# Tokens of the last two batch pairs from three sums for two patches, with differences of x

## The diff under test

Blocks of 8 time steps are numbered; patch n holds blocks n and n + 1. For an even n, both patches n and n + 1 hold block n + 1. With the first 8 taps A and the last 8 B, patch n is (A + B) x[n+1] + A (x[n] - x[n+1]) and patch n + 1 is (A + B) x[n+1] + B (x[n+2] - x[n+1]). So two patches need three sums of 8 taps. Pairs 2 and 3 are computed so: `both_patches` (with `a_sum`), `odd_patches` (with `x_dif`, which lies in `x1_t`) and `even_patches` (with x changed in place), 8 sets of 4 matmuls each. VectorE makes all odd differences and half of the even ones, GpSimd the other half; ScalarE copies the shared sums to SBUF, VectorE adds them to the own sums, and GpSimd copies the result to the other 64 partitions. Pairs 0 and 1 stay as they were. Around that, the root of the second norm's variances goes earlier on ScalarE, its reciprocal is cut in two halves, the second one behind `output_weights`, the expert weights are prepared at `m == 2`, state and token rows of pairs 2 and 3 are placed later, and some tiles move in SBUF.

```diff
+PLAIN = 2
+NU = 2 * PLAIN
...
-            return 6 if u == NU - 1 else (2, 4)[u % 2]
+            return (2, 4)[u % 2]
+        SHARED = 2
+        def pair_bank(p):
+            return 4 if p == PLAIN else 6
+        def blocks(p, f, n):
+            return x_sb[:, p % 2, f, n, :]
+        even = [slice(0, 8, 2), slice(8, 16, 2)]
+        odd = [slice(1, 8, 2), slice(9, 16, 2)]
+        x_dif = x1_t[:, :, :].rearrange("p a t -> p (a t)").rearrange("p (f i q) -> p f i q", f=2, i=NPATCH // 2)
+        def pair_tokens(p, j, half, dst):
+            return s_t[ROWS[dst], 2 * p + j, :].rearrange("p (v n) -> p n v", n=NPATCH)[
+                :, 8 * half:8 * half + 8, :].rearrange("p (i e) v -> p e i v", e=2)
...
+            def even_differences(p):
+                for half in range(2):
+                    pool.wait_ge(odd_dif, 5 * (p - PLAIN) + (1, 3)[half])
+                    nc.gpsimd.tensor_tensor(blocks(p, 0, even[half]), blocks(p, 0, even[half]), blocks(p, 0, odd[half]),
+                                            ALU.subtract).then_inc(even_dif_pool, 1)
+                pool.wait_ge(even_dif_pool, 2 * (p - PLAIN) + 2)
+            def copy_tokens(p):
+                for j in range(2):
+                    for half in range(2):
+                        pool.wait_ge(t_add, 4 * (p - PLAIN) + 2 * j + half + 1)
+                        nc.gpsimd.tensor_copy(s_t[ROWS[1 - half], 2 * p + j, :].rearrange("p (v n) -> p v n", n=NPATCH)[
+                                                  :, :, 8 * half:8 * half + 8],
+                                              s_t[ROWS[half], 2 * p + j, :].rearrange("p (v n) -> p v n", n=NPATCH)[
+                                                  :, :, 8 * half:8 * half + 8]).then_inc(t_copy, 1)
+                        pool.wait_ge(t_copy, 4 * (p - PLAIN) + 2 * j + half + 1)
+            even_differences(2)
             add_states(0)
+            even_differences(3)
             add_states(1)
...
+            copy_tokens(2)
-            pool.wait_ge(tok_mm, 2 * NU)
+            pool.wait_ge(even_mm, 2 * (PAIRS - PLAIN))
...
+            copy_tokens(3)
+            def expert_weights():
+                pool.wait_ge(w1_loaded, 16)
...
+                pool.wait_ge(w2_ready, 1)
...
+            def shared_sums(p):
+                for j in range(2):
+                    act.wait_ge(both_mm, 2 * (p - PLAIN) + j + 1)
+                    nc.scalar.activation(m_sb[:, p - PLAIN, j, :], bank[SHARED + j][:, 0:GT], ACT.Copy).then_inc(both_done, 1)
             tokens(0)
             tokens(1)
             tokens(2)
+            act.wait_ge(bc_loaded, 48)
+            act.wait_ge(fills, 2)
+            nc.scalar.activation(s2_bc[:, :, :], s2_bc[:, :, :], ACT.Sqrt, bias=eps_bn[:, :]).then_inc(s2_sqrt, 1)
             queries(0, 0)
             tokens(3)
             queries(0, 1)
-            act.wait_ge(bc_loaded, 48)
-            act.wait_ge(fills, 2)
-            nc.scalar.activation(s2_bc[:, :, :], s2_bc[:, :, :], ACT.Sqrt, bias=eps_bn[:, :]).then_inc(s2_sqrt, 1)
-            tokens(4)
+            shared_sums(2)
             act.wait_ge(par_done, 1)
             act.wait_ge(fills, 2)
             for n in range(2):
                 last = nc.scalar.activation(bn_tmp[:, n, :], par[:, 5 * n + 4, :], ACT.Sqrt, bias=eps_bn[:, :])
             last.then_inc(bn_sqrt, 1)
-            for u in range(5, NU):
-                tokens(u)
+            shared_sums(3)
...
+            def odd_differences(p, half):
+                done = 5 * (p - PLAIN)
+                if p > PLAIN:
+                    dve.wait_ge(odd_mm, p - PLAIN)
+                n = 4 if half == 0 else 3
+                for f in range(2):
+                    dve.wait_ge(x_loaded[p % 2][half][f], 32)
+                    nc.vector.tensor_tensor(x_dif[:, f, 4 * half:4 * half + n, :],
+                                            blocks(p, f, slice(8 * half + 2, 8 * half + 2 * n + 1, 2)),
+                                            blocks(p, f, slice(8 * half + 1, 8 * half + 2 * n, 2)),
+                                            ALU.subtract).then_inc(odd_dif, 1)
+                if half == 1:
+                    end = blocks(p, 1, NPATCH - 1)[:, (STRIDE // 2 - 1) * V:]
+                    nc.vector.tensor_tensor(x_dif[:, :, NPATCH // 2 - 1, :].rearrange("p f (s v) -> p f s v", v=V),
+                                            end.unsqueeze(1).unsqueeze(1).broadcast_to((128, 2, STRIDE // 2, V)),
+                                            x_sb[:, p % 2, :, NPATCH - 1, :].rearrange("p f (s v) -> p f s v", v=V),
+                                            ALU.subtract).then_inc(odd_dif, 1)
+            def even_differences(p):
+                dve.wait_ge(odd_dif, 5 * (p - PLAIN) + 4)
+                for half in range(2):
+                    nc.vector.tensor_tensor(blocks(p, 1, even[half]), blocks(p, 1, even[half]), blocks(p, 1, odd[half]),
+                                            ALU.subtract).then_inc(even_dif_dve, 1)
+            def add_shared(p, j):
+                dve.wait_ge(even_mm, 2 * (p - PLAIN) + j + 1)
+                dve.wait_ge(both_done, 2 * (p - PLAIN) + j + 1)
+                for half in range(2):
+                    own = bank[pair_bank(p) + j][ROWS[half], :].rearrange("p (e i v) -> p e i v", e=2, v=V)
+                    both = m_sb[ROWS[half], p - PLAIN, j, :].rearrange("p (i v) -> p i v", v=V)
+                    nc.vector.tensor_tensor(pair_tokens(p, j, half, half), own, both.unsqueeze(1).broadcast_to((64, 2, 4, V)),
+                                            ALU.add).then_inc(t_add, 1)
...
+            def reciprocal_roots(half):
+                dve.wait_ge(s2_sqrt, 1)
+                at = slice(EP * half, EP * half + EP)
+                nc.vector.reciprocal(s2_bc[:, at, :], s2_bc[:, at, :]).then_inc(s2_rec, 1)
             tokens(0)
+            nc.vector.tensor_tensor(a_sum[:, :, :], a_w[:, 0:STRIDE, :], a_w[:, STRIDE:PATCH, :],
+                                    ALU.add).then_inc(a_sum_done, 1)
             tokens(1)
             tokens(2)
             token_rows(0)
+            reciprocal_roots(0)
+            odd_differences(2, 0)
             tokens(3)
-            tokens(4)
+            odd_differences(2, 1)
+            even_differences(2)
             states(0)
             token_rows(1)
             dve.wait_ge(par_mm, 1)
             nc.vector.tensor_copy(par[:, :, :].rearrange("p n e -> p (n e)"),
                                   bank[par_bank][:, 0:NPAR * EP]).then_inc(par_done, 1)
-            dve.wait_ge(s2_sqrt, 1)
-            nc.vector.reciprocal(s2_bc[:, :, :], s2_bc[:, :, :]).then_inc(s2_rec, 1)
-            tokens(5)
...
             dve.wait_ge(e_mm, 1)
             for var in range(2):
                 last = nc.vector.tensor_copy(e_c[:, var, :, :].rearrange("p h d -> p (h d)"), bank[q_bank[var]][:, 0:GT])
             last.then_inc(e_done, 1)
             states(1)
-            token_rows(2)
-            tokens(6)
+            odd_differences(3, 0)
+            odd_differences(3, 1)
+            even_differences(3)
+            add_shared(2, 0)
+            add_shared(2, 1)
+            norm_parameters()
             mask_scores(0, 0)
-            tokens(7)
+            add_shared(3, 0)
...
                 mask_scores(m, 1)
+                if m == 0:
+                    add_shared(3, 1)
+                if m == 1:
+                    states(2)
+                    token_rows(3)
                 if m >= 1:
                     sum_rows(m - 1)
-                if m + 2 < NG:
+                if 1 <= m < NG - 2:
                     states(m + 2)
-                if m == 0:
-                    token_rows(3)
...
                 if m == 0:
+                    token_rows(2)
                     output_weights()
+                    reciprocal_roots(1)
...
+            def both_patches(p):
+                pe.wait_ge(a_sum_done, 1)
+                if p == PLAIN:
+                    pe.wait_ge(t_act, 3)
+                    pe.wait_ge(t_dve, 3)
+                else:
+                    pe.wait_ge(both_done, 2 * (p - PLAIN))
+                for f in range(2):
+                    for half in range(2):
+                        pe.wait_ge(x_loaded[p % 2][half][f], 32)
+                for t, (f, s) in enumerate(TAPS):
+                    for j in range(2):
+                        for half in range(2):
+                            last = mm(bank[SHARED + j][ROWS[half], 0:GT].rearrange("p (i v) -> p i v", v=V),
+                                      a_sum[ROWS[j], t, :], input_steps(p)[ROWS[j], f, s, odd[half], :], start=(t == 0))
+                        if t == STRIDE - 1:
+                            last.then_inc(both_mm, 1)
+            def odd_patches(p):
+                if p == PLAIN:
+                    pe.wait_ge(t_act, 4)
+                    pe.wait_ge(t_dve, 4)
+                else:
+                    pe.wait_ge(state_done, 2)
```

(130 more changed lines are left out.)

## What the kernel has to compute

```python
def _L0_tok_ref(x, W):                       # x (8, 64, 128, 64)
    xp = jnp.pad(x, ((0, 0), (0, 0), (0, 8), (0, 0)), mode='edge')
    idx = jnp.arange(16)[:, None] * 8 + jnp.arange(16)[None, :]
    patches = jnp.transpose(xp[:, :, idx, :], (0, 4, 2, 3, 1))
    xf = jnp.fft.rfft(patches, axis=-2, norm='ortho')
    x_emb = jnp.concatenate([xf.real, xf.imag], ...) @ W.T     # flattened over frequency and channel
    return x_emb.reshape(B, V * N, -1)                         # (8, 1024, 64)
def _L0_attn_ref(s, Q, E):
    qs = einsum('bti,hij->bhtj', s, Q)
    Omega = einsum('bhtj,buj->bhtu', qs, s) * tril
    return einsum('bhtu,bhui->bti', Omega, einsum('hij,buj->bhui', E, s))
h = _L0_tok_ref(x, W)
h = layernorm(h + _L0_attn_ref(h, Q, E))
h = layernorm(h + ffn(h))       # 8 experts, gates from the mean over the batches
```

## Baseline

| | before |
|---|---|
| median of 3 runs | 323.06 us (320.99 to 324.06) |
| the profiled execution's time | 320.71 us |
| its span in the profile | 318.8 us |
| busy TensorE, VectorE, ScalarE, GpSimd | 311.4, 209.1, 164.0, 57.3 us |
| granted TensorE clock | 0.996 |
| HBM read, written | 20.73 MB, 2.13 MB |

### One profiled run, no edit

One profiled execution on the slowest core, in us unless ns is written; L12 is line 12 of the kernel. 1 busy time (PEld: TensorE's weight loads), 2 busy tenths in 40 slices (PEclk: granted clock), 3 DMA queues, 4 the chain that ended last, 5 costly groups with the idle time before them and its releaser, 6 DMA issues.

```text
span 318.8 us, 12313 instructions
## 1 busy us (share of the span) xinstructions
PE 311.4 (98%) x5397; PEld 244.1 (77%) x5397; DVE 209.1 (66%) x365; ACT 164.0 (51%) x299; POOL 57.3 (18%) x131
## 2 busy tenths in 40 slices
PE   8999999999999999999999999899999999999994
PEld 6688998876999888898878898697554655677752
DVE  2144338637576677666686677546898768787885
ACT  3044473345644564544544845455748658556731
POOL 0000002404222333221332212200401101100100
PEclk9999999999999999999999999999999999999998
DMA  7999992010000000000000004100000051110112
GB/s 283 377 365 411 368 415 102 3 36 2 4 2 2 5 2 2 6 2 2 2 4 2 4 2 118 22 2 2 2 2 0 3 144 59 34 35 2 35 35 66
DMA packets 7913, 23.64 MB, mean 74 GB/s; under 512 B 1525, under 2 KB 4125, under 8 KB 6837
## 3 DMA queue, kind: packets, MB, share of 16 engines
q1 hardware_dynamic: 6820, 21.72, 18.8%
q10 hardware_dynamic: 1040, 1.14, 1.1%
HBM read 20.73 MB, written 2.13 MB: 72 GB/s over the span
## 4 chain that ended last, share of the span: by engine, by line
PE 96%; DVE 2%; issue 1%; ACT 1%
PE bank L840 96%; DVE o_sb L591 1%; DVE o_ln L832 0%; ACT w_t L398 0%; ACT h L421 0%; PE bank L1308 0%; DVE warm L527 0%; DVE o_ln L780 0%; DVE y_sb L814 0%; ACT sqf L517 0%; DVE rstd L829 0%; ACT ex L426 0%; DVE var L824 0%; DVE rstd L775 0%; PE bank L1082 0%
## 5 line engine op out<-in xcount | busy, mean ns | idle before, releaser
L840 PE MATMUL bank<-x_sb,a_w 64*64 64x256 f32 (+1 forms) x1024 | 57.2, 371 | 0.0
L398 ACT ACTIVATE w_t<-bank 128x512 f32<-128x512 f32 x63 | 34.3, 595 | 43.1 <-PE bank L840 43.1
L840 PEld LDWEIGHTS bank<-x_sb,a_w 64*64 64x64 f32 x1024 | 46.7, 133 | 8.2 <-issue 0.3
L749 DVE SCALAR_TENSOR_TENSOR h2w<-bank,nb,w_bc 128x512 f32<-128x512 f32 x64 | 44.8, 745 | 7.9 <-PE bank L840 7.4
L591 DVE TENSOR_TENSOR o_sb<-bank,dup 128x512 f32<-128x512 f32 x64 | 41.1, 683 | 9.4 <-PE bank L840 9.1
L840 PE MATMUL bank<-h,w_s 64*64 64x512 f32 x256 | 39.0, 595 | 0.3 <-ACT h L421 0.3
L544 DVE COPY s_t<-bank 64x256 f32<-64x256 f32 x32 | 19.4, 606 | 29.9 <-PE bank L840 29.6
L373 ACT ACTIVATE s_t<-bank 64x256 f32<-64x256 f32 x32 | 19.8, 618 | 37.1 <-PE bank L840 36.8
L840 PE MATMUL bank<-x_t,w_s 64*64 64x512 f32 x256 | 38.3, 592 | 0.0
L285 POOL TENSOR_TENSOR g_sb<-g_sb,st_sb 128x64 f32<-128x64 f32 x60 | 19.2, 320 | 105.1 <-DVE st_sb L563 38.9
L421 ACT ACTIVATE h<-bank,scb 128x512 f32<-128x512 f32 x32 | 24.9, 777 | 25.2 <-PE bank L840 25.1
(11 more groups left out here) (119 smaller groups left out, 407.6 us busy)
## 6 DMA issues: line engine op xcount, KB each, us to landing
x_sb<-in_x SPq DMA_DIRECT2D x8, 1152.0 KB, 9.3
x_sb<-in_x SPq DMA_DIRECT2D x8, 896.0 KB, 14.3
w_bc<-w_dram SPq DMA_DIRECT2D x4, 512.0 KB, 6.9
result<-o_ln SPq DMA_DIRECT2D x7, 256.0 KB, 2.2
wg<-in_L_tok_W SPq DMA_DIRECT2D x1, 306.0 KB
e_nat<-in_L_attn_E ACTq DMA_DIRECT2D x2, 128.0 KB, 12.4
g_bc<-in_L_ffn_g ACTq DMA_DIRECT2D x1, 256.0 KB, 15.5
s_bc<-in_L_ffn_v ACTq DMA_DIRECT2D x1, 256.0 KB, 18.1
```

The lines of the kernel that those rows point to most:

```text
L398: nc.scalar.activation(dst, bank[w_bank[j]][:, :].rearrange("p (k h t) -> p k h t", k=2, h=HP), ACT.Copy).then_inc(w_done, 1)
L749: nc.vector.scalar_tensor_tensor(h2w[:, n % 2, j, ep, :], bank[z2_bank(s, j)][:, :], nb2[:, ep:ep + 1], w_bc[:, ep, cols], ALU.max, ALU.mu ...
L840: return nc.tensor.matmul(o, lhs_t, rhs, start=start, stop=stop, skip_group_check=True)
```

## Expected

The prediction took TensorE to bound the token stage: 6.6 us of matmuls removed, some 4.4 waited away, 2.2 left, so 323.1 less 2.2 gives 320.9 us, range 317.2 to 323.9.

## Timing with the edit

The kernel now needs 1.5% more time.

The changed kernel takes 327.38 us (median of 4 runs, 325.50 to 327.60), the kernel before 322.02 us in the same comparison (4 runs, 320.85 to 324.06). The ratio is 1.015 with a 95% interval of 1.0089 to 1.0211: it is slower, by about 1.5%. The predicted time was 320.9 us.

What follows compares the result with a forecast made beforehand.

Steps and rivals of the forecast that it cites:

- the price of the differences on VectorE: VectorE's differences of a pair: 0.65 us per 512 elements, estimated 1.2 for 1,024, so 7.3 us for a pair.
- about 4 us of idle time: TensorE waiting for the work added on VectorE, GpSimd and ScalarE: some 4.4 of the 6.6 us removed are waited away.
- What was removed: Token matmuls on TensorE: 8 of 32 sets dropped in each of two pairs, 16 in all, 6.6 us.
- The copy of the parameters behind the first pair's differences: On VectorE, after the first pair's even differences end near 49.2 us: this copy ends near 50.2 us.
- a reciprocal: VectorE's half reciprocal of the root, half of 3.34 us, ahead of the differences: ends near 39.5 us.
- The root's wait for br: ScalarE's root waits for br until 37.1 us; query banks come free at 38.9, not 37.0; TensorE idles about 2 us.
- The load of ScalarE's function table: On ScalarE at the moved root: 1.3 us more if the table load goes behind the wait, part of the slower case.
- 2.2 us were predicted to stay of 6.6: Net gain of the whole kernel: 6.6 us removed on TensorE, some 4.4 waited away, 2.2 left.
- The prediction's sentence on the slower side: Table load behind the wait and differences at 2 us each: VectorE's chain grows some 5 us, 326 us; slower by over 1%: 0.16.

## Afterwards

### Why the prediction was wrong

Predicted were 320.9 us (317.2 to 323.9) against a measured 327.38, and a small gain where there was a loss of 1.5%.

**The main cause of the slowdown is a step that the prediction left out: VectorE and GpSimd, given float32 differences of SBUF data at the same time, hold each other up.** The step that failed is the price of the differences on VectorE: 7.3 us for a pair, with no term for GpSimd's operations beside them, and no wait of TensorE for the second pair's. Each pair's last odd difference took 2.83 us on VectorE beside GpSimd's subtraction and 0.68 us without it, and TensorE stood 2.51 us for the first pair's and 2.83 us for the second's. With GpSimd's operations placed behind VectorE's, and nothing else changed, the kernel took 322.89 us, 1.0023 of before; with those operations reduced to 8 elements it took 321.18, 0.9964 of before. The change itself took 327.38, 1.015 of before. The Trainium skill, SBUF — State Buffer, section "SBUF: two separate sides", describes the pair of ports that VectorE and GpSimd share as "an **exclusive lock**, not a bandwidth split", taken for a whole instruction by a VectorE operation with two SBUF inputs or by one of GpSimd that reads SBUF. The trace agrees: the VectorE operation ended 0.54 us after the end of GpSimd's in both pairs, and copies from PSUM beside a GpSimd operation took 2.46 us, no more than before.

**The clock was missing from the sum.** It was at 1.00 throughout the rows of before, and the prediction, which foresaw about 4 us of idle time, gave the idle time no second price. Behind the first wait the granted clock was 0.61 and 0.54 for 4 us, and 64 records took 5.37 us, not 3.69: with TensorE kept busy in the wait they took 3.69, and the first row sums of the attention came about 1.5 us earlier. Not every gap had this price: behind the second wait, 2.83 us, and behind two gaps of 1.6 us in the kernel without GpSimd's differences, the clock was 1.00.

**What was removed was sized right.** The page after has 640 token records with the old weights on x, 128 with the summed weights and 128 on the odd differences, 896 in place of 1,024: 128 fewer, which is one unit, or 6.6 us.

**VectorE's own prices were right, but one kind of operation was left out.** 1.2 us was predicted for 1,024 elements and 1.22 was measured for one alone; a pair takes 7.15 us without GpSimd beside it (4.12 + 0.68 + 2.35; 7.3 predicted). That had some luck in it, because the price was read from an addition with one input in PSUM, which says nothing of two SBUF inputs. The additions of the shared sum, 64x512 into a strided output, took 1.02 us each and had no term. No wait of TensorE ends on them directly, but they are 2% of the changed kernel's chain of waits, ahead of the masked scores. The copy of the parameters behind the first pair's differences, predicted at 50.2 us, came at 50.29, and that is luck: 2.15 us of collision stood against a reciprocal that ended 1.4 us earlier than predicted, as ScalarE didn't wait for br in this late start. Without GpSimd's differences, in an early start, it came at 49.30.

**The root's wait for br was right for early starts.** The prediction let the root of the variances, moved ahead of the query copies on ScalarE, wait for the load of the small tensor br until 37.1 us, with 2 us of idle time on TensorE for the query copies. With GpSimd's differences left out and an early start, ScalarE waited 4.08 us for br and TensorE 1.6 for the copies; in the profiled execution of the change, which began 2.8 us later, it waited for neither. With root and reciprocal back in later places beside the new order of GpSimd the kernel took 318.94 us, 0.9930 of before, some 3 us less than with the order alone; that this gain is the wait for br is argued, as no trace of that kernel shows an early start. The load of ScalarE's function table, which the prediction took to be either ahead of the wait or behind it, was ahead (31.46, the root at 36.82).

**Without the collision there is a net gain, but a smaller one.** 2.2 us were predicted to stay of 6.6. The kernel without GpSimd's differences, whose tokens are wrong, took 0.9964 of before, 1.2 us less (0.1 to 2.2), and the one that does all the work with GpSimd behind VectorE gained nothing (1.0023). The first had 1.7 us less span than before, 0.4 of it from an earlier start. Its waits of TensorE sum to 1.6 + 1.6 + 1.1 + 0.3 + 0.3 = 4.9 us, against 4.4 predicted to be waited away; the 1.1, for the token rows, was not foreseen. The prediction's sentence on the slower side (326 us, at 2 us for each difference) came nearer to the time; beside GpSimd the seven differences of the second pair took 1.67 us each on average (6.25 + 2.82 + 2.60), but what made them so was not in it.

**The accounts of the two profiled executions close.** From the span before, 318.8: 2.5 for the later start, less 6.6 removed, plus 7.0 of waits between 28 and 100 us less the 0.3 of before, plus 1.7 for the slow records, gives 323.1; the span was 323.6. So in this pair of executions 2.5 of the 4.8 us are the later start, which isn't the change's. The clean comparison is that with GpSimd moved behind VectorE, which began the tokens as late (10.69 us, and 10.79 in the change) and had 4.8 us less span.

What stays open: why the other executions of the change were 2 us longer than the profiled one. Their mean clock was 0.986 to 0.989 and not 0.991; they have no trace here. The wait for br may play a part. In the three kernels that have the root moved ahead and were profiled with a late start, that execution was the fastest of its runs (325.50 of 4, 320.65 of 10, 324.29 of 4), and in the two with the root back it was the slowest (328.43 and 321.56 of 10 each). But the early start of the kernel without GpSimd's differences was the fastest of its 10 as well, which doesn't fit. Nor is it explained why a start is early or late, or why one wait of 2.5 us lowered the clock and one of 2.8 did not.

### What to carry to other kernels

Before work goes to GpSimd, look at what VectorE does at that moment: if VectorE reads two inputs from SBUF and GpSimd reads SBUF too, one stops until the other is through, and it doesn't help that GpSimd's work is off the critical path. Put GpSimd's operation beside VectorE's copies from PSUM, or behind its last urgent operation. When an instruction moves ahead in an engine's fixed list, move the latest of its waits with it in your sum, and put it behind whatever TensorE needs from that engine. And where a kernel has TensorE busy throughout, count what an idle stretch may do to the clock: one of 2.5 us cost 1.7 more in slower matmuls here, and another of 2.8 us nothing.

### What the runs showed of the hardware

- A VectorE `tensor_tensor` with both inputs in SBUF (float32, 128 partitions) took 0.68 us for 512 elements and 1.22 for 1,024, and 2.83 and up to 3.42 beside one of GpSimd. GpSimd's took 2.36 us for 1,024 alone and 2.99 to 3.22 where one of VectorE was already running, but no more than 2.36 where its own had started first, by 0.02 us. Its four small additions of states took 3.57 us beside VectorE's differences and 1.51 alone, and two of its copies of 64x256, with a single input, 1.85 and 0.85. So it goes both ways, and the one that starts first isn't slowed.
- The pace of TensorE's first matmuls differs between executions: 8 warming records took 1.99 us in the profile before and 3.78 in that of the change, while the granted clock reads 1.00 in both stretches. In this phase the clock's records don't tell the pace; the durations do.
- An earlier start isn't always an earlier end. Without GpSimd's differences the tokens began at 7.96 us and the first shared sums at 40.15; with GpSimd behind VectorE they began at 10.69 and 40.52. Of that lead TensorE's waits for the query copies behind the root (1.6 us) and for the load of x (0.3) took 1.9 us back.
